# Spreading an attention's output projection over all heads, joining two norms into one, and giving half of a recurrence's products to TensorE

## Chip, cores and metric

One Trainium2 chip, all eight cores. Each core runs the same program on its own input; there is no traffic between them. The metric is the device time of the slowest core, in microseconds. A core has TensorE (matmuls, PE in the profile), VectorE (DVE), ScalarE (ACT), GpSimd (POOL) and SyncE (SP), which issues the DMAs. Each engine works through its own list in order and waits on semaphores.

## What is computed

Two sequences of 512 tokens, 256 features; four sublayers with a residual and a layer norm behind each:

```python
x = layernorm(x + attention_16_heads_of_16(x))              # weights given in fp4 steps
x = layernorm(x + L0_ffn(x))      # ln1 -> attention (16 heads of 128, RoPE, causal), + x; ln2 -> MoE (4 experts, top 2)
x = layernorm(x + L1_attn(x))     # rmsnorm -> in_proj, conv, then over time, for 512 channels and 16 states:
#   h = exp(dt * A) * h + (dt * u) * B;   y = sum(h * C) + D * u;   out = out_proj(y * silu(z)) + residual
x = layernorm(x + L1_ffn(x))      # MoE, 8 experts, top 2
```

A core computes one block of 128 tokens of one sequence (`out` is 128x256). It runs both attentions and the first MoE on all 512 tokens, then shifts its tokens so that its own block is the last, and for that block alone computes the recurrence's output and the last MoE.

## The kernel before

Five blocks of code follow one another: first attention (a), second attention (b, `with nc.Block()` at L581), MoE (m, L991), recurrence (c, L1211), last MoE (d, L1515). At the end of a block all engines wait for one another.

**Second attention.** 16 heads of 128, four row tiles each: 64 steps `s`, `h = s // 4`, `i = s % 4`. At step i the scores have `(i+1)*128` columns. Per step: TensorE `scores` (L648 to L651; three float32r products of high and low parts and the mask); VectorE the negated row maximum (L852); ScalarE exp (L785); VectorE the reciprocal of the row sum (L857) and the scaling of the probabilities (L860); TensorE `turn` (L659), LAG = 3 steps later, transposes them; ScalarE copies them to `prT` (L792). After step 3 `weigh(h-1)` (L669) multiplies with the values, and `out_head` (ScalarE, L763) adds a bias and writes `attT[:, h, :]`. Beside this runs the preparation of later heads: `project(h, c)` (L620 to L622; c = 0 queries, c = 1 keys) into a bank `xb_of(h, c)`; VectorE's `rotate` (L831, L835) reads it in three pieces into `b_part` and counts them in `b_parts`, six per head; GpSimd's `add_up` (L886) joins the parts, ScalarE's `split_head` (L770) rounds to the high part, GpSimd's `split_heads` (L894) takes the low one; `split_qk` and `split_v` do the same for weights. `values(i, c)` (L633 to L635) computes the values of two heads in two halves, `take_values` (ScalarE, L757) copies them. The banks: two for scores, two for turned probabilities, one for the weighed values, three (`xb`) for projections and values. The order on each engine is written out by hand (`ahead`, the table ROTATE, `add_up`).

The output projection `attT @ wo` is 64 matmuls (4 row tiles by 16 heads). Its accumulators are op = three xb banks and a scores bank, which come free only at the end: `out_project_early` puts 39 of them between the steps of the last two heads, the other 25 come after the last `weigh`. Then VectorE adds the residual (L869) and takes the norm's statistics tile by tile.

**Norms.** A norm is, per tile of 128 tokens, BATCH_NORM_STATS and AGGREGATE (L121, L123), variance plus eps (L115), GpSimd's power -0.5 (L148), and `norm_apply` (L139). Behind the first attention two norms follow one another (the sublayer's own and ln1), behind the MoE one norm, the shift (L1140, L1143), and in block c an RMS norm with ScalarE's squares (L1297) and L1371. `transpose_tokens` (L156) turns the result, `evac_act` and `evac_dve` scale it and split it into high and low parts.

**Recurrence.** For the last block only the state at its start and the states inside it are needed. 64 steps q (16 states n by 4 channel groups m): ScalarE `decay` (L1338) writes exp(A * reach), 128x512, to a ring of six banks; GpSimd `dbu = du * B` (L1501, 128x512); VectorE `arrive` (L1433) multiplies the past 384 columns with dbu and sums them, `scan` (L1441) runs over the last 128, `times_c` (L1450) multiplies by C; TensorE sums over the states by an identity matmul (L1281). B and C are spread over the partitions by a bf16 matmul (`spread_b`, L1269), copied by `copy_b` (L1332). The step sizes end in VectorE's `dt` (L1420) and `reach` (L1425) for four groups; ScalarE copies the last 128 columns of reach (L1349).

## Time and profile before

| | |
|---|---|
| median of 3 runs | 547.49 us (544.15 to 548.75) |
| the profiled execution | 546.61 us |
| its span on the slowest core | 544.8 us |
| second attention, first projection to the last output tile | 118.5 to 330.1 |
| recurrence, GpSimd's first to last product of 64 | 423.4 to 501.7 |

```profile
PE 411.3 (75%) x2276; PEld 285.8 (52%) x2276; DVE 372.4 (68%) x862; ACT 264.4 (49%) x627; POOL 230.0 (42%) x192
```

The span is that from the first to the last instruction; the execution has 1.8 us more around it. PE is TensorE's matmuls, PEld its weight loads, the percentages are shares of the span. PEclk in later rows is TensorE's granted clock as a share of 2.4 GHz. The shares are averages over stages with quite different limits, so each stage is read by itself. A row says engine, line, operation, output and inputs; in brackets the idle time ahead of the instruction and what ended it.

### The profile page before, as it was taken

What the parts mean: (1) busy time and instruction counts of PE and PEld (TensorE: products, weight loads), DVE (VectorE), ACT (ScalarE), POOL (GpSimd) and SP (SyncE); (2) the same over time, 40 slices, a digit from 0 to 9 for tenths busy, and PEclk for the clock granted to TensorE, in tenths of its full rate; (3) what the DMA queues carried; (4) which work ended last, traced back from release to release, by engine and by line L of the source; (5) the groups of instructions that cost most, each with busy time, mean ns of one, the idle gap of its engine ahead of it and who ended that gap; (6) DMA issues with size and microseconds to landing.
All of it is one profiled execution on the core that took longest, in us unless ns stands there. A gap on an engine that the chain in (4) does not pass through costs nothing. (4 is left out here: it accounts for less than half of the span.)

```text
span 544.8 us, 7272 instructions; the slowest of 8 cores (538.5 to 544.8 us)
## 1 busy us (share of the span) xinstructions
PE 411.3 (75%) x2276; PEld 285.8 (52%) x2276; DVE 372.4 (68%) x862; ACT 264.4 (49%) x627; POOL 230.0 (42%) x192
## 2 busy tenths in 40 slices
PE   3999998748889889889898996992772154454696
PEld 1565655536667667767676885791531011011354
DVE  0466566466969889898895323967479799889332
ACT  0667767113555666656654411531349456656121
POOL 1000000317676667766762000415004999998000
PEclk9989889958989999999999997796795555555699
DMA  6700000012331111021000002300890000000000
GB/s 168 221 2 2 1 2 1 1 49 69 101 113 51 37 49 40 20 77 40 1 1 2 2 0 47 108 1 5 240 336 18 1 1 2 0 1 0 1 0 10
DMA packets 16026, 24.77 MB, mean 45 GB/s; under 512 B 4431, under 2 KB 8531, under 8 KB 15732
## 3 DMA queue, kind: packets, MB, share of 16 engines
q1 hardware_dynamic: 15988, 24.32, 15.0%
q8 instruction: 18, 0.29, 0.2%
q14 instruction: 20, 0.16, 0.1%
HBM read 24.18 MB, written 0.13 MB: 45 GB/s over the span
## 5 line engine op out<-in xcount | busy, mean ns | idle before, releaser
L1501 POOL TENSOR_TENSOR c_dbu<-c_du,c_bs 128x512 f32<-128x512 f32 x64 | 78.4, 1262 | 0.0
L1281 PE MATMUL psum<-c_hc,ident 128*128 128x512 f32 x32 | 33.2, 1140 | 49.0 <-DVE c_hc L1450 49.0
L785 ACT ACTIVATE b_pr<-psum,b_nmax 128x128 f32<-128x128 f32 (+1 forms) x64 | 33.7, 527 | 55.7 <-DVE b_nmax L852 55.5
L886 POOL TENSOR_TENSOR b_qk<-b_part 128x512 f32<-128x512 f32 x32 | 43.3, 1353 | 39.3 <-DVE b_part L835 39.2
L860 DVE TENSOR_SCALAR b_pr<-b_pr,b_rsum 128x128 f32<-128x128 f32 (+1 forms) x64 | 48.2, 753 | 2.3
L835 DVE SCALAR_TENSOR_TENSOR b_part<-psum,b_bqk,b_rope 64x512 f32<-64x512 f32 x64 | 48.0, 750 | 2.1
L852 DVE TENSOR_REDUCE b_nmax<-psum 128x1 f32<-128x128 f32 (+1 forms) x64 | 31.3, 490 | 25.5 <-PE psum L651 24.2
L894 POOL TENSOR_TENSOR b_qk_l<-b_qk,b_qk_h 128x512 fp32r<-128x512 f32 x32 | 41.1, 1297 | 14.6 <-ACT b_qk_h L770 14.6
L1281 PEld LDWEIGHTS psum<-c_hc,ident 128*128 128x128 f32 x32 | 8.0, 312 | 70.0 <-DVE c_hc L1450 70.0
L543 POOL TENSOR_TENSOR b_wqk_l<-b_wqk,b_wqk_h 128x512 fp32r<-128x512 f32 x2 | 2.5, 1266 | 97.3 <-ACT b_wqk_h L452 97.3
L1433 DVE SCALAR_TENSOR_TENSOR psum<-psum,c_dbu 128x384 f32<-128x384 f32 x64 | 35.9, 560 | 10.2 <-ACT psum L1338 5.7
L1338 ACT ACTIVATE psum<-c_reach,c_nega 128x512 f32<-128x512 f32 x64 | 40.6, 682 | 1.1 <-DVE c_reach L1425 0.7
L501 DVE TENSOR_REDUCE a_nmax<-psum 128x2 f32<-128x256 f32 (+3 forms) x32 | 26.3, 821 | 21.4 <-PE psum L328 21.0
L620 PE MATMUL psum<-xh,b_wqk_h 128*128 128x512 f32 x64 | 29.2, 457 | 14.7 <-DVE b_part L835 11.6
L148 POOL TENSOR_TENSOR rstd<-var_eps,power 128x2 f32<-128x2 f32 (+1 forms) x12 | 8.5, 712 | 70.5 <-DVE var_eps L115 70.0
L441 ACT ACTIVATE a_pr<-psum,a_nmax 128x128 f32<-128x128 f32 (+3 forms) x64 | 33.1, 523 | 5.9 <-DVE a_nmax L501 5.4
L689 PE MATMUL psum<-b_wo,b_attT 128*128 128x256 f32 x128 | 29.8, 382 | 2.2 <-ACT b_attT L763 2.2
L1441 DVE TENSOR_TENSOR_SCAN psum<-psum,c_h,c_dbu 128x128 f32<-128x128 f32 x64 | 31.1, 486 | 0.0
L337 PE MATMUL psum<-ident,a_pr 128*128 128x128 f32 x160 | 26.3, 299 | 4.6 <-DVE a_prT L508 4.5
L659 PE MATMUL psum<-ident,b_pr 128*128 128x128 f32 x160 | 28.2, 275 | 0.0
L648 PE MATMUL psum<-b_qk_h 128*128 128x128 f32 (+1 forms) x64 | 25.9, 404 | 2.7 <-POOL b_qk_l L894 2.7
L831 DVE SCALAR_TENSOR_TENSOR b_part<-psum,b_bqk,b_rope 128x512 f32<-128x512 f32 x32 | 23.8, 743 | 5.5 <-PE psum L622 5.2
(249 smaller groups left out, 1154.0 us busy)
## 6 DMA issues: line engine op xcount, KB each, us to landing
b_wqk<-in_b_wqk SPq DMA_DIRECT2D x16, 256.0 KB, 2.9
d_up<-in_d_wup SPq DMA_DIRECT2D x8, 512.0 KB, 11.6
b_wv<-in_b_wv SPq DMA_DIRECT2D x8, 256.0 KB, 2.7
b_wo<-in_b_wo SPq DMA_DIRECT2D x1, 2048.0 KB, 10.8
d_dn<-in_d_wdn SPq DMA_DIRECT2D x8, 256.0 KB, 11.4
a_wqkv<-in_a_wqkv SPq DMA_DIRECT2D x4, 384.0 KB, 7.9
b_rope<-in_b_rope SPq DMA_DIRECT2D x1, 1024.0 KB, 8.7
m_up<-in_m_wup SPq DMA_DIRECT2D x4, 256.0 KB, 3.3
```

The costliest lines, as they stand in the source:

```text
L441: act.activation(pr[s % 6][:, 0:w], sc_of(u, n)[:, 0:w], ACT.Exp, bias=nmax[:, s:s + 1], scale=1.0, accum_out=ssum[:, s:s + 1]).then_inc(s ...
L785: act.activation(pr[s % (LAG + 1)][:, 0:w], sc[s % 2][:, 0:w], ACT.Exp, bias=nmax[:, s:s + 1], scale=1.0, accum_out=ssum[:, s:s + 1]).then ...
L835: ins = v.scalar_tensor_tensor(out=t[lo:lo + half_p, 1, :], in0=xb_of(h, c)[hi:hi + half_p, :], scalar=bqk[lo:lo + half_p, c, 1, h:h + 1], ...
L852: v.tensor_reduce(nmax[:, s:s + 1], sc[s % 2][:, 0:w], AX.X, ALU.max, negate=True).then_inc(sem("b_max"), 1)
L860: v.tensor_scalar(p, p, rsum[:, s - 1:s], None, ALU.mult).then_inc(sem("b_pr"), 1)
L886: pool.tensor_tensor(qk[c][:, :], part[c][:, 0, :], part[c][:, 1, :], ALU.add).then_inc(sem("b_qk"), 1)
L894: pool.tensor_tensor(qk_l[h % 2][c][:, :], qk[c][:, :], qk_h[h % 2][c][:, :].bitcast(F32), ALU.subtract).then_inc(sem("b_qk_lo"), 1)
L1281: pe.matmul(yacc[:, :], ident[:, :], hc[n % 2][:, :, :].rearrange("p m s -> p (m s)"), start=(n == 0), stop=(n == NS - 1)).then_inc(sem("c ...
L1338: act.activation(decayed(q)[:, :], reach[:, m, :], ACT.Exp, scale=nega[:, m, n:n + 1]).then_inc(sem("c_da"), 1)
L1433: v.scalar_tensor_tensor(out=e, in0=e, scalar=1.0, in1=dbu[n % 2][:, m, 0:PAST], op0=ALU.mult, op1=ALU.mult, accum_out=h0[:, q:q + 1]).the ...
L1441: v.tensor_tensor_scan(e, e, dbu[n % 2][:, m, LAST], h0[:, q:q + 1], ALU.mult, ALU.add).then_inc(sem("c_scan"), 1)
L1501: pool.tensor_tensor(dbu[n % 2][:, m, :], du[:, m, :], bs[n % 2][:, :], ALU.mult).then_inc(sem("c_dbu"), 1)
```

## The change

In the second attention there are now two projection banks (c = 0, c = 1), one bank of turned probabilities, and two banks `acc` that hold the four output tiles throughout; both are set to zero by a matmul with zero weights, and every output product accumulates (start=False). `attT` is three rotating buffers, and the four products of head h-2 stand in steps 0 to 2 of head h. `values` goes into xb[0] at step 2 of heads 1 to 14, after `scores`; `weigh` stands ahead of `turn` at step 3. Who scales the probabilities stays as it was (VectorE); ROTATE is one table for all heads. The wo DMA is issued at h = 2 instead of 4. `add_up` and `split_head` on GpSimd go one (h, c) at a time.

The norm pairs are one: with v the variance, the second factor is (v * (1 + eps) + eps * eps) ^ -0.5, computed beside the first by `norm_vars_twice` and `pool_rstd_twice`. After the first attention res is written after the evacuation. After the MoE the shift works tile by tile on the normed tokens, ScalarE writing the first term; the squares and L1371 go; the recurrence rebuilds the residual's last tile from row factors.

In the recurrence the products of channel groups 0 and 1 come from TensorE: `du` is transposed once, ScalarE builds a diagonal matrix of B per state (`spread_diag`, four 128x128 activations), and four float32 matmuls of 128 columns give one product in PSUM. Groups 2 and 3 stay on GpSimd, which also takes over the product with C, once per state (128x4x128). Decays go alternately to three banks and three SBUF tiles.

```diff
+        def norm_vars_twice(v, own, tiles):
+
+            own.sync()
+            v.tensor_scalar(twice[:, 0, tiles], mv[:, tiles, 1], EPS, None, ALU.add).then_inc(sem("var_twice"), 1)
+            v.tensor_scalar(twice[:, 1, tiles], mv[:, tiles, 1], 1.0 + EPS, EPS * EPS, ALU.mult,
+                            ALU.add).then_inc(sem("var_twice"), 1)
...
-                    norm_apply(v, own, 1, pre, res)
-                    own.sync()
-                    norm_stats_all(v, own, res)
-                    norm_apply(v, own, 3, res, nrm, sem("a_nrm"))
+                            norm_vars_twice(v, own, half(t // HT))
+                    norm_apply(v, own, 1, pre, nrm, sem("a_nrm"), by=twice[:, 1, :])
                     evac_dve(v, own, 0, sem("a_turn2"), ln1w, ln1b)
+                    norm_apply(v, own, 1, pre, res, sem("a_res"), by=twice[:, 0, :])
...
-                        if h == 4:
+                        if h == 2:
                             sp.dma_start(wo[:, :, :], a["b_wo"].rearrange("(h p) n -> p h n", p=P)).then_inc(sem("b_wo"), 16)
...
-                        if h % 2 == 1 and c == 0 and h > 3:
-                            pe.wait_ge(sem("b_val"), h - 1)
-                        elif h % 2 == 0 and c == 1 and h > 2:
+                    def project(h, c):
+                        pe.wait_ge(sem("b_wqk_lo"), h + 1)
+                        if c == 0 and h >= 4:
                             pe.wait_ge(sem("b_val"), h - 1)
                         elif h:
-                            pe.wait_ge(sem("b_parts"), 6 * (h - 1) + 3 * (2 - h % 2))
-
-                    def project(h, c):
-                        pe.wait_ge(sem("b_wqk_lo"), h + 1)
-                        wait_bank(h, c)
-                        x = xb_of(h, c)
+                            pe.wait_ge(sem("b_parts"), 6 * (h - 1) + 3 * (c + 1))
+                        x = xb[c]
...
                         if i:
-                            pe.wait_ge(sem("b_parts"), 12 * i + 6 + 3 * c)
+                            during = 2 * i - 1 + c
+                            if during + 2 < B_H:
+                                pe.wait_ge(sem("b_parts"), 6 * (during + 2) + 3)
+                            else:
+                                pe.wait_ge(sem("b_val"), 1 + during)
...
                     def turn(s):
                         pe.wait_ge(sem("b_pr"), s + 1)
-                        if s >= 2:
-                            pe.wait_ge(sem("b_prT"), s - 1)
+                        if s:
+                            pe.wait_ge(sem("b_prT"), s)
                         for j in range(s % NT + 1):
-                            ins = pe.transpose(tp[s % 2][:, j * P:(j + 1) * P], pr[s % (LAG + 1)][:, j * P:(j + 1) * P],
+                            ins = pe.transpose(tp[:, j * P:(j + 1) * P], pr[s % (LAG + 1)][:, j * P:(j + 1) * P],
                                                ident[:, :])
...
```
(Second attention, TensorE's order, VectorE's rotations, ScalarE and GpSimd:)
```diff
+                    def out_project(h, t):
+                        if t == 0:
+                            pe.wait_ge(sem("b_out"), h + 1)
+                        if t == 0 and h == 0:
+                            pe.wait_ge(sem("b_wo"), 16)
+                        pe.matmul(total(t), attT[h % 3][:, t * P:(t + 1) * P], wo[:, h, :],
+                                  start=False, stop=(h == B_H - 1 and t % 2 == 1)).then_inc(sem("b_oproj"), 1)
+
+                    pe.wait_ge(sem("b_none"), 1)
+                    for n in range(2):
+
+                        pe.matmul(acc[n][:, :], none_bf[:, :], ident_bf[:, :].unsqueeze(1).to_broadcast([P, NT, P]),
+                                  start=True, stop=False)
                     pe.wait_ge(sem("x_lo"), 2)
...
                     for s in range(B_STEPS):
                         h, i = s // NT, s % NT
                         scores(s)
-                        ahead(h, i)
-                        if s > FIRST:
-                            out_project_early(s - FIRST - 1)
+                        if i < 2 and h + 2 < B_H:
+                            project(h + 2, i)
+                        if i == 2 and 0 < h < B_H - 1:
+                            values((h + 1) // 2, 1 - h % 2)
+                        if i == NT - 1 and h:
+                            weigh(h - 1)
                         if s >= LAG:
                             turn(s - LAG)
-                        if i == NT - 1 and h:
-                            weigh(h - 1)
-                    for n in range(LAG):
-                        turn(B_STEPS - LAG + n)
-                        out_project_early(B_STEPS - FIRST - 1 + n)
+                        if h >= 2 and i < 3:
+                            for t in ((0, 1), (2,), (3,))[i]:
+                                out_project(h - 2, t)
+                    turn(B_STEPS - 3)
+                    turn(B_STEPS - 2)
+                    for t in range(NT):
+                        out_project(B_H - 2, t)
+                    turn(B_STEPS - 1)
                     weigh(B_H - 1)
...
                     def out_head(h):
                         act.wait_ge(sem("b_weighed"), h + 1)
-                        act.activation(attT[:, h, :], ob[:, :], ACT.Identity, bias=bv[:, h:h + 1]).then_inc(sem("b_out"), 1)
+                        if h >= 3:
+                            act.wait_ge(sem("b_oproj"), NT * (h - 2))
+                        act.activation(attT[h % 3][:, :], ob[:, :], ACT.Identity, bias=bv[:, h:h + 1]).then_inc(sem("b_out"), 1)
 
...
-                            split_head(h + 1, 1)
+                        if i < 2 and h + 1 < B_H:
+                            split_head(h + 1, i)
+                        if i == 1 and h % 2 == 1 and h < B_H - 1:
+                            split_v((h + 1) // 2)
                         if i == 2 and h + 3 < B_H:
                             split_qk(h + 3)
-                        if i == 2 and h % 2 == 0 and 0 < h < B_H:
-                            take_values(h // 2, 1)
-                        if i == 3 and h % 2 == 0 and h + 2 < B_H:
-                            split_v(h // 2 + 1)
+                        if i == 3 and 0 < h < B_H - 1:
+                            take_values((h + 1) // 2, 1 - h % 2)
...
-                    ROTATE = (((1, 1, 2),), (), ((2, 0, 0), (2, 0, 1)), ((2, 0, 2),)), \
-                             (((1, 1, 0), (1, 1, 1)), ((1, 1, 2), (2, 0, 0)), ((2, 0, 1), (2, 0, 2)), ((2, 1, 0), (2, 1, 1)))
+                    ROTATE = (((1, 1, 2),), ((2, 0, 0), (2, 0, 1)), ((2, 0, 2), (2, 1, 0)), ((2, 1, 1),))
...
                     v.wait_ge(sem("b_hb"), NT)
                     for t in range(NT):
-                        v.wait_ge(sem("b_oproj"), t + 1)
-                        v.tensor_tensor(pre[:, t, :], op[t][:, 0:D], pre[:, t, :], ALU.add).then_inc(sem("b_h"), 1)
+                        v.wait_ge(sem("b_oproj"), NT * (B_H - 1) + t // HT * HT + HT)
+                        v.tensor_tensor(pre[:, t, :], total(t), pre[:, t, :], ALU.add).then_inc(sem("b_h"), 1)
...
-                            split_heads(h + 1)
+                            add_up(h + 1, 1)
+                            split_head(h + 1, 0)
+                            split_head(h + 1, 1)
+                        if h % 2 == 1 and h < B_H - 1:
+                            split_v((h + 1) // 2)
                         if h + 3 < B_H:
                             split_qk(h + 3)
                         if h + 2 < B_H:
-                            if h % 2 == 0:
-                                split_v(h // 2 + 1)
-                            add_up(h + 2)
+                            add_up(h + 2, 0)
...
```
(Behind the MoE, and the recurrence on TensorE, ScalarE and GpSimd:)
```diff
+                    norm_apply(v, own, 5, acc, pre, sem("m_pre"), by=twice[:, 1, :])
+
+                    v.wait_ge(sem("m_kept"), 1)
+                    for t in range(1, NT):
+                        v.wait_ge(sem("m_kept"), t + 1)
+                        for n in range(1, t + 1):
+                            if n > 1:
+                                own.sync()
+                            ins = v.scalar_tensor_tensor(out=nrm[:, t, :], in0=pre[:, t - n, :], scalar=shift[:, n:n + 1],
+                                                         in1=nrm[:, t, :], op0=ALU.mult, op1=ALU.add)
+                            if n < t:
+                                own.mark(ins)
+                            else:
+                                ins.then_inc(sem("c_nrm"), 1)
 
                 @blk.gpsimd
...
+                    def drive(r):
+
+                        n, k = r // 2, r % 2
+                        pe.wait_ge(sem("c_diag"), n + 1)
+                        if n == 0:
+                            pe.wait_ge(sem("c_duT"), k + 1)
+                            if k:
+                                pe.wait_ge(sem("c_cs"), KI)
+                        if r >= 3:
+                            pe.wait_ge(sem("c_scan"), 2 * (r - 3) + 1)
+                        for j in range(NT):
+                            ins = pe.matmul(TURNED[r % 3][:, j * P:(j + 1) * P], duT[k][:, j * P:(j + 1) * P],
+                                            diag[n % 2][:, j, :], start=True, stop=True)
+                        ins.then_inc(sem("c_driven"), 1)
 
                     pe.wait_ge(sem("c_split"), 1)
                     spread_b(0)
...
-                        pe.matmul(yacc[:, :], ident[:, :], hc[n % 2][:, :, :].rearrange("p m s -> p (m s)"),
-                                  start=(n == 0), stop=(n == NS - 1)).then_inc(sem("c_sum"), 1)
+                    pe.wait_ge(sem("c_bT"), 1)
+                    turn_u(0, bank[0])
+                    pe.wait_ge(sem("c_bs"), 1)
+                    turn_u(1, bank[1])
+                    for n in range(NS + 2):
+                        if n < NS:
+                            drive(2 * n)
+                            if n == 0:
+                                spread_b(1)
+                            drive(2 * n + 1)
+                            if n + 2 < NS:
+                                spread_b(n + 2)
+                        if n >= 2:
+                            pe.wait_ge(sem("c_hc"), n - 1)
...
+                    def spread_diag(n):
+                        if n == 0:
+                            act.wait_ge(sem("c_bT"), 1)
+                        if n >= 2:
+                            act.wait_ge(sem("c_driven"), 2 * (n - 1))
+                        for j in range(NT):
+                            ins = act.activation(diag[n % 2][:, j, :], ident[:, :], ACT.Copy, scale=bT[:, j, n:n + 1])
+                        ins.then_inc(sem("c_diag"), 1)
...
                     copy_b(0)
+                    spread_diag(0)
                     act.wait_ge(sem("c_nega"), 1)
                     act.wait_ge(sem("c_gz"), 1)
+                    for m in range(KI):
+                        act.wait_ge(sem("c_dt"), m + 1)
+                        act.activation(reach[:, m, LAST], dt[:, m, LAST], ACT.Copy).then_inc(sem("c_reach_last"), 1)
+                        if m < 2:
+                            copy_u(m, bank[m])
                     for q in range(STEPS):
-                        n, m = q // KI, q % KI
...
+                    def drive(r):
+                        n, m = at(2 * r + 1)
                         pool.wait_ge(sem("c_bs"), n + 1)
                         if n == 0:
                             pool.wait_ge(sem("c_du"), m + 1)
+                        if r >= 4:
+                            pool.wait_ge(sem("c_scan"), 2 * (r - 4) + 2)
+                        pool.tensor_tensor(dbu[r % 4][:, :], du[:, m, :], bs[n % 2][:, :], ALU.mult).then_inc(sem("c_dbu"), 1)
+
+                    def times_c(n):
+                        pool.wait_ge(sem("c_scan"), KI * (n + 1))
+                        if n == 0:
+                            pool.wait_ge(sem("c_cs"), KI)
                         if n >= 2:
-                            pool.wait_ge(sem("c_scan"), q - 2 * KI + 1)
-                        pool.tensor_tensor(dbu[n % 2][:, m, :], du[:, m, :], bs[n % 2][:, :],
-                                           ALU.mult).then_inc(sem("c_dbu"), 1)
-                    pool_rstd(pool, 11, slice(0, 1))
+                            pool.wait_ge(sem("c_sum"), n - 1)
+                        pool.tensor_tensor(hc[n % 2][:, :, :], hs[n % 3][:, :, :],
+                                           cs[:, n * P:(n + 1) * P].unsqueeze(1).to_broadcast([P, KI, P]),
+                                           ALU.mult).then_inc(sem("c_hc"), 1)
+
...
```

## Rows read from the trace of the kernel before

**Rows 1.** Table of stretches: busy us and count per engine, granted clock, DMA share, GB/s.
```profile
262.50:285.00 22.50, 20.51 (x123) 16.28 (x122) 20.32 (x38) 13.47 (x36) 15.87 (x13) 1.00 0.00 1
...
450.00:500.00 50.00, 24.58 (x29) 6.37 (x29) 44.50 (x165) 32.16 (x54) 50.00 (x42) 0.50 0.00 1
```
**Rows 2.** Timeline, TensorE, second attention: instructions behind a gap (start, duration, what).
```profile
244.43 0.47 PE L620 MATMUL psum<-xh,b_wqk_h 128*128 128x512 f32 x1 [1.69 <-DVE b_part L835]
...
259.83 2.42 PE L669 MATMUL psum<-b_prT,b_val 128*128 128x512 f32 x8 [0.31 <-ACT b_prT L792]
...
266.38 0.47 PE L620 MATMUL psum<-xh,b_wqk_h 128*128 128x512 f32 x1 [1.69 <-DVE b_part L835]
```
**Rows 3.** Timeline, a step of the last head: scores, output products, maximum, scaling.
```profile
303.48 0.43 PE L648 MATMUL psum<-b_qk_h 128*128 128x384 f32 x1
...
304.16 1.95 PE L689 MATMUL psum<-b_wo,b_attT 128*128 128x256 f32 x8
304.37 0.56 DVE L852 TENSOR_REDUCE b_nmax<-psum 128x1 f32<-128x384 f32 x1 [1.90 <-PE psum L651]
...
305.03 0.35 DVE L860 TENSOR_SCALAR b_pr<-b_pr,b_rsum 128x256 f32<-128x256 f32 x1
```
**Rows 4.** Timeline, a GpSimd product and a scaling beside it; and the group of rotation pieces.
```profile
214.74 1.28 POOL L894 TENSOR_TENSOR b_qk_l<-b_qk,b_qk_h 128x512 fp32r<-128x512 f32 x1
...
214.77 1.40 DVE L860 TENSOR_SCALAR b_pr<-b_pr,b_rsum 128x256 f32<-128x256 f32 x1
...
L835 DVE SCALAR_TENSOR_TENSOR b_part<-psum,b_bqk,b_rope 64x512 f32<-64x512 f32 x64 | 48.0, 750 | 2.1
```
**Rows 5.** Timeline, the first scores of head 14 and the last output tile.
```profile
283.97 0.31 PE L648 MATMUL psum<-b_qk_h 128*128 128x128 f32 x1
...
330.10 0.42 DVE L869 TENSOR_TENSOR pre<-psum,pre 128x256 f32<-128x256 f32 x1 [4.08 <-PE psum L689]
```
**Rows 6.** Timeline, the norms behind the first attention and behind the MoE.
```profile
109.55 0.74 DVE L139 TENSOR_SCALAR res<-pre,mv,rstd 128x256 f32<-128x256 f32 x2 [0.27 <-POOL rstd L148]
...
113.87 0.73 DVE L139 TENSOR_SCALAR scratch<-res,mv,rstd 128x256 f32<-128x256 f32 x2 [0.26 <-POOL rstd L148]
...
375.76 2.33 DVE L1143 SCALAR_TENSOR_TENSOR res<-pre,shift,res 128x768 f32<-128x768 f32 x3
...
378.61 0.42 ACT L1297 ACTIVATE pre<-res 128x256 f32<-128x256 f32 x1 [11.62 <-PEq L991]
...
380.93 2.05 PE L156 MATMUL psum<-ident,scratch 128*128 128x128 f32 x8 [10.81 <-DVE scratch L1371]
```
**Rows 7.** GpSimd's products as a group, and the recurrence's start, one state and its end.
```profile
L1501 POOL TENSOR_TENSOR c_dbu<-c_du,c_bs 128x512 f32<-128x512 f32 x64 | 78.4, 1262 | 0.0
...
415.01 1.28 ACT L1338 ACT_TABLE_LOAD   x1
...
421.41 0.29 ACT L1349 ACTIVATE c_reach<-c_dt 128x128 f32<-128x128 f32 x1
...
434.57 0.60 ACT L1332 ACTIVATE c_bs<-psum 128x512 f32<-128x512 f32 x1 [3.09 <-PE psum L1269]
435.07 2.51 ACT L1338 ACTIVATE psum<-c_reach,c_nega 128x512 f32<-128x512 f32 x4
...
507.83 3.78 PE L1286 MATMUL psum<-c_wout,c_gz 128*128 128x256 f32 x8 [1.94 <-DVE c_gz L1467]
```
**Rows 8.** Table of stretches, TensorE alone: busy us and count, granted clock.
```profile
150.00:152.00 2.00, 0.60 (x4) 1.00 1.09 358
154.00:156.00 2.00, 2.00 (x12) 0.50 0.47 131
...
158.00:160.00 2.00, 2.00 (x15) 1.00 0.00 0
...
286.00:288.00 2.00, 0.69 (x7) 1.00 0.00 0
290.00:292.00 2.00, 2.00 (x13) 1.00 0.00 0
```

326 lines of the change are left out of this document (158 added, 168 removed).

## The prediction

> **What bounds the kernel now.** I read the table of stretches first: it shows which engine is full where. In the second attention TensorE is busy 20.5 of 22.5 us at full clock and VectorE 20.3; in the recurrence GpSimd is busy 50.0 of 50 and TensorE runs at clock 0.50 [rows 1]. Then the timeline of TensorE alone, for the gaps. A pair of heads takes 21.95 us (244.43 to 266.38), with gaps of 1.69 and 0.31: 19.95 us of work, 10.0 a head, in a period of 10.98 [rows 2]. So this stage is bound by TensorE's ordered work, with 1 us a head of waiting for VectorE. The recurrence is bound by GpSimd's 64 products, 78.4 us [rows 7]. The list of waits puts nothing larger on either path, and the chain that ended last covers only the last 30 us, so I argue by stage. A sum of profiled terms is made against the span of 544.8 us; the execution had 1.8 us around it (546.61), and lies 0.9 under the median of 547.49.
>
> **The order in the attention.** Per head, TensorE's list loses nothing and gains four output products: 1.95 us for 4 (8 instructions) [rows 3]. Work per head is 10.0 + 1.95 = 11.95. What decides is where the list now waits.
>
> *Values at step 2.* They are written to xb[0], so they wait for count 6(h+2)+3, the third piece of head h+2's first rotation. VectorE issues that piece in its own step 2, after its maximum over the scores that TensorE has just made. Behind the waiting values stand the turn, an output product and step 3. The chain from the start of the scores: 0.89 to VectorE's start (303.48 to 304.37), 0.66 to the scaling (305.03), 0.35 for it [rows 3], 0.75 for the rotation piece [rows 4], and 0.15 to TensorE (an estimate, from waits whose ends lie 0.1 to 0.2 apart): 2.80. The scores take 0.68 (303.48 to 304.16), so TensorE waits 2.1 when nothing disturbs. But the scaling of 256 columns beside a GpSimd product took 1.40 instead of 0.35 [rows 3, 4], which makes 3.2. Walking one head through the new orders, GpSimd starts its second split (1.3 us) about 0.7 us before that scaling wants to start, since both follow from ScalarE's work at step 1; the scaling then loses about 0.6. I take 2.75; bounds 2.1 and 3.2. Heads 1 to 13 have this wait.
>
> The row of 1.40 beside 0.35 is what decides between these bounds. The Trainium skill (SBUF — State Buffer, Who interferes with whom) says that VectorE in a two-port mode and GpSimd take a shared port pair as an exclusive lock for a whole instruction. The trace agrees: the 1.40 starts 0.03 behind a GpSimd product of 1.28. Were there no such lock, the wait would be 2.1 and the attention 12 x 0.65 = 8 us cheaper.
>
> *Projection at step 0.* From head 4 on project(h,0) waits for the copy of the values, which ScalarE makes at step 3 behind the copy of a turn that TensorE now issues last in step 3, behind the weighing. Turn to copy 0.2, 128 columns 0.3, values 0.6 (like the 0.60 of a 512-wide copy) [rows 7], semaphore 0.1: the projection can start 1.15 after the head starts, the scores are done at 0.41: a wait of 0.74. Bounds 0 and 0.9.
>
> The one bank for turned probabilities costs nothing: turn(s) comes over 2 us after turn(s-1), the copy needs 0.9. One period is 11.95 + 2.75 + 0.74 = 15.4. For heads 2 to 13: 12 x (15.4 - 10.98) = +53.0. Heads 0 and 1 have no output products and are held by VectorE's first rotations; head 1 has the new wait: +1.5. The two matmuls that zero the banks, 512 columns at half clock, +0.9. The 2 MB of wo start two heads earlier, ahead of wqk[3]; hidden behind head 0's rotations, at worst +2.
>
> *The end.* Before, head 14 starts at 283.97 and VectorE takes the last output tile at 330.10 [rows 5]: 46.1 us, of which 64 output products are 31. After: an instruction streaming 512 columns takes 1.95/8 = 0.24 [rows 3], so a projection's six, and the values' twelve of half that, 1.46 each. Head 14 is 10.0 - 2.9 (two projections) + 1.95 = 9.0; head 15, without values, 7.5; then a chain through one turned bank: out_head 0.9, copy 0.5, turn 0.24, four products 1.95, turn 0.36, copy 0.95, weighing 2.3, out_head 1.05, four products 1.95, sum 10.2. In all 26.7, so -19.4. But the norm's statistics now follow the last four products, two tiles at a time: 4 x 1.05 from 1 us before the end instead of 1.3 behind it: +2.1.
>
> **Joined norms.** First attention: the second norm's round goes, from 109.55 to 113.87: -4.3 [rows 6]. One more variance instruction +0.2, and the four res tiles (0.37 each) now stand last on VectorE, ahead of the end of the block, which all engines wait for: +1.5. Sum -2.6. Before the recurrence: TensorE's first transposition came 2.84 us after the shift's last instruction (375.76 + 2.33 = 378.09 to 380.93); of that the block's change is 0.5 (378.61) [rows 6]; -2.3. The shift becomes 6 instructions of 256 columns, some 0.4 each with their waits, and ScalarE's copies beside them: 2.5 + 0.2 in place of 3.1: -0.4 to -0.5. Sum -2.8. The small row factors and res (about 1.3 on VectorE) are hidden by the input projection at half clock; uncovered they cost 1.3.
>
> **Recurrence.** GpSimd: 32 + 16 products of 1.22 = 59 (plus a broadcast operand, unseen: bounds 59 and 64). VectorE loses the 64 products with C: 64 x 0.87 = 56. ScalarE: a 512-wide copy occupies 0.50 (434.57 to 435.07), four exponentials 2.44 [rows 7]; four new 128-wide scalings have no row of their own; the 128-wide copy took 0.29 [rows 7], back to back about 0.24, at most 0.34: 0.97 to 1.36. I take 0.97: 3.9 per state, bounds 3.9 and 4.3. ScalarE becomes the bound. Its start gets later: all four reach copies stand ahead of the first exponential, the last ends at 421.70, then the table load of 1.28, until now hidden at 415.01 [rows 7]: 423.0. From there 64 x 0.61 + 15 x 0.50 + 15 x 0.97 + 2.0 (C copies) = 63.1, and 2 until TensorE is fast: 488.1. Scan 1.2, last product 1.3, sum 1.2, gating 1.9: the output projection starts at 493.9 instead of 507.83 [rows 7]: -13.9. The extra transposition and copy ahead: +0.2.
>
> TensorE per state: 2 x 8 instructions of 2 passes over 128 columns, half the columns of an output product's (0.24 at full clock [rows 3], 3.78/8 = 0.47 at half, 507.83 [rows 7]): 16 x 0.12 = 1.9 or 16 x 0.235 = 3.8; the sum 1.0 or 1.9; the spreading of one pass over 512 columns 0.25 or 0.5. Together 3.2 or 6.2. At half it would be busy throughout, and behind such a stretch, 154 to 156, the clock stood at 1.00 from 158 [rows 8]; at full it has 80%. So I expect the high level (2.4 GHz), and the output projection at it: 3.78 becomes 2.0, -1.8.
>
> **Clock in the attention.** The new waits are 2.75 us. Behind 150 to 152, where TensorE was busy 0.60 of 2 us, the clock stood at 0.50 from 154 to 156; behind 286 to 288, busy 0.69 of 2, it stayed at 1.00 [rows 8]. A fall of some 3 us costs up to 1.5. Bounds 0 and 13 x 1.5 = 20; I take +4.
>
> Sum: -2.6 + 0.9 + 1.5 + 53.0 - 19.4 + 2.1 - 2.8 + 0.2 - 13.9 - 1.8 + 4 = +21.2. Span 566.0, execution 567.8: 568.
>
> **Rivals.**
> 1. *Faster: the bank is free in time.* If VectorE's third piece lands before the scores at step 2 end, a head costs its work, 11.95: 12 x 3.45 and head 1's 1.5 and the clock's 4 less: 568 - 41.4 - 5.5 = 521. The orders speak against it, since the piece stands behind the maximum over those very scores. It decides at a head of 14.0 us: below, the whole is faster. 0.12, with the cases in between that end under -1%.
> 2. *Short waits.* Scaling undisturbed and values copied in time: 11.95 + 2.1 = 14.05, 12 x 1.35 = 16 and the clock's 4 less: 548. GpSimd's schedule would have to drift. 0.12.
> 3. *The clock falls in every head*: 16 more, 584. Against it: the gap that left the clock at 1.00 [rows 8]. 0.17.
> 4. *TensorE stays at half in the recurrence*: 16 x 6.2 = 99 instead of 64, and the -1.8 gone: 604. Against it: the rise at 158 [rows 8]. 0.06.
> 5. *Forecast*, 0.53: 568, its own range 556 to 578.
>
> Range for 8 in 10: 542 to 588, which reaches to rivals 2 and 3 and leaves out rivals 1 and 4. A change of under 1% (5.5 us) can't be told from none. Faster by over 1% 0.13, within 1% 0.10, slower 0.77: the forecast, rivals 3 and 4 and a part of rival 2.
>
> **What would show it.** Right: TensorE's wait ahead of the values, put down to VectorE's rotation, of 2 to 3 us, 13 times; another of about 0.7 ahead of the projection, put down to ScalarE's value copy; a head period near 15.4; VectorE's busy share falling to two thirds; 27 us from head 14 to the last product; the stretch from the first exponential to the last at 65 us with clock 1.00 and ScalarE over 90% busy. Wrong: a head period under 14, or a recurrence at clock 0.50.

## The result and the profile after

| | before | after |
|---|---|---|
| median | 547.12 us | 590.44 us |
| ratio, with its 95% interval | | 1.080 (1.075 to 1.085) |
| span of the profiled execution | 544.8 us | 587.9 us |
| cores, shortest to longest span | | 577.8 to 587.9 us |

Slower by 43 us, where +21 were predicted: the sign was right and the time lies just outside the range of 542 to 588. In some executions the cores of one die show a lower clock and take longer; every time and median here is of executions without that. The page of the changed kernel, its first part, answers to the row shown under "Time and profile before".

```profile
PE 450.6 (77%) x2546; PEld 332.2 (56%) x2546; DVE 348.7 (59%) x793; ACT 287.3 (49%) x690; POOL 208.9 (36%) x173
```

TensorE is busy 39 us longer, VectorE and GpSimd 24 and 21 us less, mostly by the products that the recurrence moved. None of these shares explains 43 us; the stretches do.

**Where the 43 us are.** I cut both traces at the same seven events and compared the lengths of the eight stretches, each trace on its slowest core (core 2 before, core 5 after). The starts that are not among the rows ahead of the prediction (timeline of the kernel before, TensorE and VectorE: first scores of heads 0 and 2, the MoE's router, VectorE's first work on the convolution):

```profile
130.17 0.33 PE L648 MATMUL psum<-b_qk_h 128*128 128x128 f32 x1 [0.82 <-POOL b_qk_l L894]
...
152.47 0.33 PE L648 MATMUL psum<-b_qk_h 128*128 128x128 f32 x1 [1.87 <-POOL b_qk_l L894]
...
336.70 3.54 PE L1003 MATMUL psum<-m_wr,scratch 128*128 128x4 f32 x16 [3.17 <-PEq L581]
...
392.01 0.87 DVE L1376 TENSOR_SCALAR c_dtap<-ident,c_cw 128x128 f32<-128x128 f32 x4 [6.53 <-DMA c_wout<-in_c_wout]
```

The same events in the changed kernel (head 14 begins at 349.73), with the first exponential and the output projection of the recurrence:

```profile
126.99 0.33 PE L659 MATMUL psum<-b_qk_h 128*128 128x128 f32 x1 [1.44 <-POOL b_qk_l L876]
...
154.74 0.31 PE L659 MATMUL psum<-b_qk_h 128*128 128x128 f32 x1
...
349.73 0.31 PE L659 MATMUL psum<-b_qk_h 128*128 128x128 f32 x1
...
388.53 3.55 PE L991 MATMUL psum<-m_wr,scratch 128*128 128x4 f32 x16 [3.07 <-PEq L594]
...
445.27 0.87 DVE L1444 TENSOR_SCALAR c_dtap<-ident,c_cw 128x128 f32<-128x128 f32 x4 [8.42 <-DMA c_wout<-in_c_wout]
...
476.45 0.72 ACT L1403 ACTIVATE c_decays<-c_reach,c_nega 128x512 f32<-128x512 f32 x1
...
550.21 3.78 PE L1332 MATMUL psum<-c_wout,c_gz 128*128 128x256 f32 x8 [1.94 <-DVE c_gz L1527]
```

| stretch | before | after | measured | predicted |
|---|---|---|---|---|
| to the first scores | 130.2 | 127.0 | -3.2 | -1.7 |
| heads 0 and 1 | 22.3 | 27.8 | +5.5 | +1.5 |
| heads 2 to 13 | 131.5 | 195.0 | +63.5 | +57.0 (53.0 and the clock's 4) |
| head 14 to the router | 52.7 | 38.8 | -13.9 | -17.3 |
| router to the convolution | 55.3 | 56.7 | +1.4 | -2.8 |
| convolution to the first exponential | 24.3 | 31.2 | +6.9 | +6.9 |
| first exponential to output projection | 91.5 | 73.8 | -17.8 | -20.6 |
| from there to the end | 37.0 | 37.7 | +0.7 | -1.8 |
| sum | 544.8 | 587.9 | +43.1 | +21.2 |

A difference of 1 or 2 us in one stretch is not told from nothing here. In the code ahead of the change, which is the same in both kernels, the last statistics of the first attention start at 107.80 before and 106.75 after, and on the other cores of the two executions anywhere from 101.2 to 105.9; so 1.05 of the -3.2 in the first row lies ahead of the change, and -2.1 behind it.

**A head.** The list of waits of TensorE from 150 to 330 shows three kinds ahead of matmuls (total us, times, longest):

```profile
PE psum L644 <- DVE b_part L820: 14.6, 6, 2.4
PE psum L644 <- POOL b_wv_l L888: 13.4, 5, 2.7
PE psum L627 <- ACT b_val L744: 6.5, 11, 0.6
```

The wait ahead of the values (L644) is there in every head. In even heads it is put down to VectorE's rotation, 2.43 us, as forecast; in odd heads to GpSimd's low part of the value weights, 2.69 us, which no step had named. In head 11 (timeline, VectorE and GpSimd) the piece that frees the bank ends at 309.04 and the weights at 309.38:

```profile
308.06 1.32 POOL L888 TENSOR_TENSOR b_wv_l<-b_wv,b_wv_h 128x512 fp32r<-128x512 f32 x1
308.29 0.75 DVE L820 SCALAR_TENSOR_TENSOR b_part<-psum,b_bqk,b_rope 64x512 f32<-64x512 f32 x1
```

So in odd heads a further bank alone would not have taken this wait away: the values stand too early for their weights as well. The projection waits 0.59 for the value copy. Timeline, TensorE: the starts of heads 10 to 13, then the values of head 11:

```profile
284.71 0.31 PE L659 MATMUL psum<-b_qk_h 128*128 128x128 f32 x1
...
299.62 0.31 PE L659 MATMUL psum<-b_qk_h 128*128 128x128 f32 x1
...
309.44 0.38 PE L644 MATMUL psum<-b_wv_h,xh 128*128 128x256 f32 x1 [2.69 <-POOL b_wv_l L888]
309.66 0.29 PE L645 MATMUL psum<-b_wv_l,xh 128*128 128x256 f32 x1
...
311.16 0.41 PE L644 MATMUL psum<-b_wv_h,xh 128*128 128x256 f32 x1
311.38 0.41 PE L645 MATMUL psum<-b_wv_l,xh 128*128 128x256 f32 x1
...
316.43 0.31 PE L659 MATMUL psum<-b_qk_h 128*128 128x128 f32 x1
...
332.93 0.31 PE L659 MATMUL psum<-b_qk_h 128*128 128x128 f32 x1
```

Head 10 takes 14.91 us, head 11 16.81, head 12 16.50, with almost the same waits. What differs is seen in the values: behind the wait they start 0.12 us apart and end 0.22 apart, half the speed. The table of stretches gives head 10 and head 11 (PE, PEld, DVE, ACT, POOL busy, granted clock):

```profile
284.70:299.60 14.90, 11.88 (x69) 9.53 (x68) 9.18 (x19) 6.79 (x17) 5.84 (x5) 1.00 0.02 6
299.60:316.40 16.80, 13.52 (x68) 11.07 (x67) 9.11 (x19) 7.82 (x19) 8.00 (x7) 0.90 0.10 33
```

Head 10 is 11.88 of work and 3.02 of waiting, at 1.00; head 11 has 13.52 for the same work at 0.90. Of the twelve heads three stayed near 15 (heads 2, 5 and 10), nine took 16.5 to 16.8. The prediction had 15.4 and 0.3 for the clock. It is not the luck of one core: on each of the eight cores of this execution nine of the twelve heads take 16.5 to 16.8, and the twelve together 194.9 to 195.0. Only which heads stay short differs (2, 6 and 10 on five cores, 4, 9 and 13 on two), and no run shows what decides it.

**The recurrence.** One state on ScalarE (timeline), and TensorE's clock (table of stretches, TensorE alone: busy us, clock):

```profile
515.94 0.59 ACT L1378 ACTIVATE c_bs<-psum 128x512 f32<-128x512 f32 x1
516.41 0.69 ACT L1403 ACTIVATE psum<-c_reach,c_nega 128x512 f32<-128x512 f32 x1
517.03 0.72 ACT L1403 ACTIVATE c_decays<-c_reach,c_nega 128x512 f32<-128x512 f32 x1
517.64 1.28 ACT L1386 ACTIVATE c_diag<-ident,c_bT 128x128 f32<-128x128 f32 x4
518.82 0.69 ACT L1403 ACTIVATE psum<-c_reach,c_nega 128x512 f32<-128x512 f32 x1
519.43 0.72 ACT L1403 ACTIVATE c_decays<-c_reach,c_nega 128x512 f32<-128x512 f32 x1
520.04 0.59 ACT L1378 ACTIVATE c_bs<-psum 128x512 f32<-128x512 f32 x1
```
```profile
490.00:540.00 50.00, 37.78 (x231) 1.00 0.00 1
540.00:550.00 10.00, 5.62 (x20) 0.77 0.00 0
550.00:560.00 10.00, 6.37 (x16) 0.50 0.00 1
```

A state takes 4.10 (515.94 to 520.04), ScalarE without a gap; the four scalings take 1.18 of it (517.64 to 518.82), not 0.97. TensorE runs at 1.00 until 540 and falls when only sums are left.

### The profile page after: what moved, and what is told of

It is laid out like the page before. It is cut to its first block and busy times, and to the rows that moved or that the text cites. A ratio compares the mean times of both kernels' runs of the same rounds, so it can differ in the third digit from the quotient of the medians.

```text
span 587.9 us, 7765 instructions; the slowest of 8 cores (577.8 to 587.9 us)
## 1 busy us (share of the span) xinstructions
PE 450.6 (77%) x2546; PEld 332.2 (56%) x2546; DVE 348.7 (59%) x793; ACT 287.3 (49%) x690; POOL 208.9 (36%) x173
## 5 line engine op out<-in xcount | busy, mean ns | idle before, releaser
L876 POOL TENSOR_TENSOR b_qk_l<-b_qk,b_qk_h 128x512 fp32r<-128x512 f32 x32 | 40.8, 1278 | 29.5 <-ACT b_qk_h L759 29.3
L1304 PEld LDWEIGHTS psum<-c_diag,c_duT 128*128 128x128 f32 x256 | 32.4, 204 | 31.0 <-ACT c_diag L1386 24.8
L1304 PE MATMUL psum<-c_diag,c_duT 128*128 128x128 f32 x256 | 35.3, 294 | 19.0 <-ACT c_diag L1386 13.6
L644 PE MATMUL psum<-b_wv_h,xh 128*128 128x256 f32 x64 | 20.7, 324 | 33.3 <-POOL b_wv_l L888 18.7
L1560 POOL TENSOR_TENSOR c_dbu<-c_du,c_bs 128x512 f32<-128x512 f32 x32 | 40.3, 1278 | 7.3 <-ACT c_bs L1378 6.5
L844 DVE TENSOR_SCALAR b_pr<-b_pr,b_rsum 128x128 f32<-128x128 f32 (+1 forms) x64 | 41.3, 645 | 2.3
L689 PE MATMUL psum<-b_wo,b_attT 128*128 128x256 f32 x128 | 39.0, 415 | 2.7 <-ACT b_attT L752 2.7
L882 POOL TENSOR_TENSOR b_wqk_l<-b_wqk,b_wqk_h 128x512 fp32r<-128x512 f32 x14 | 17.8, 1269 | 56.3 <-ACT b_wqk_h L733 56.3
L783 ACT ACTIVATE b_prT<-psum 128x128 f32<-128x128 f32 (+3 forms) x32 | 14.0, 437 | 48.1 <-PE psum L670 48.1
L558 POOL TENSOR_TENSOR b_wqk_l<-b_wqk,b_wqk_h 128x512 fp32r<-128x512 f32 x2 | 2.5, 1266 | 96.3 <-ACT b_wqk_h L469 96.3
L783 ACT ACTIVATE scratch<-psum 128x128 f32<-128x128 f32 (+3 forms) x32 | 14.0, 438 | 43.1 <-PE psum L670 43.1
L644 PEld LDWEIGHTS psum<-b_wv_h,xh 128*128 128x128 f32 x64 | 13.4, 209 | 35.0 <-POOL b_wv_l L888 19.7
```

What stands on the lines that cost most here:

```text
L644: pe.matmul(dst, x_h, wv_h[:, kt, :], start=(kt == 0), stop=False)
L689: pe.matmul(total(t), attT[h % 3][:, t * P:(t + 1) * P], wo[:, h, :], start=False, stop=(h == B_H - 1 and t % 2 == 1)).then_inc(sem("b_opr ...
L844: v.tensor_scalar(p, p, rsum[:, s - 1:s], None, ALU.mult).then_inc(sem("b_pr"), 1)
L876: pool.tensor_tensor(qk_l[h % 2][c][:, :], qk[c][:, :], qk_h[h % 2][c][:, :].bitcast(F32), ALU.subtract).then_inc(sem("b_qk_lo"), 1)
L1304: ins = pe.matmul(TURNED[r % 3][:, j * P:(j + 1) * P], duT[k][:, j * P:(j + 1) * P], diag[n % 2][:, j, :], start=True, stop=True)
L1560: pool.tensor_tensor(dbu[r % 4][:, :], du[:, m, :], bs[n % 2][:, :], ALU.mult).then_inc(sem("c_dbu"), 1)
```

## The experiments

Theory: values at step 2, into the one bank they can use, make the list wait 2.4 to 2.7 us a head, and the clock falls behind this wait in most heads, some 1.6 us each time. Rivals: the long heads have another cause than the clock; or the engines beside TensorE hold the period.

**e1: the wait filled.**

```diff
                         if i == 2 and 0 < h < B_H - 1:
+                            for k in range(10):
+                                pe.matmul(acc[k % 2][:, :], none_bf[:, :],
+                                          ident_bf[:, :].unsqueeze(1).to_broadcast([P, NT, P]), start=False, stop=False)
                             values((h + 1) // 2, 1 - h % 2)
```


> The changed kernel, with ten matmuls by zero weights (bf16, 512 columns, 0.21 us each at full clock) put on TensorE's list ahead of the values at step 2 of heads 1 to 14; they add zero to the accumulating banks, and 2.1 us of them fit into the wait of 2.4 to 2.7 us. Theory A (the wait itself costs little more than its length, and the clock that falls behind it costs the rest: heads 2 to 13 take 14.9 us where it stays up and 16.5 to 16.8 where it falls): clock 1.00 through the attention, period 14.9 to 15.2, heads 2 to 13 in 180 us in place of 195, the whole 590 - 16 = 574. Theory B (the long heads have another cause, such as banks or memory shared with other engines): the period stays at 16.6 and the whole at 590 or above. Should TensorE not be idle while it waits but late for another reason, the ten come on top: 14 x 2.1 = 29 more, 620.

Measured: 574.6 us, ratio 1.052 (1.048 to 1.055). Timeline, then table of stretches, TensorE:

```profile
310.67 2.32 PE L711 MATMUL psum<-ident_bf,b_none 128*128 128x512 bf16 x10
313.27 0.36 PE L644 MATMUL psum<-b_wv_h,xh 128*128 128x256 f32 x1 [0.28 <-DVE b_part L824]
```
```profile
153.20:333.80 180.60, 168.65 (x915) 1.00 0.08 26
```

Ten more matmuls a head, and the whole is 15.8 us faster, though in head 14, which has no such wait, they cost 2.1 (12.22 in place of 10.15). Heads 2 to 13 take 180.6 in place of 195.0, head 1 1.9 less: the clock costs 14.4 + 1.9 = 16.3. The rest of heads 2 to 13, 180.6 - 131.5 = +49.1, is work and waits. Of the wait, 0.28 to 0.5 us are left behind the ten.

**e2 and e3: the values elsewhere.** e2 puts them at step 3 ahead of the weighing, e3 behind it; ScalarE takes them ahead of its copy of the turn. The diff is e2's; in e3 the two new lines stand below the weighing.

```diff
-                        if i == 2 and 0 < h < B_H - 1:
-                            values((h + 1) // 2, 1 - h % 2)
+                        if i == 3 and 0 < h < B_H - 1:
+                            values((h + 1) // 2, 1 - h % 2)
                         if i == NT - 1 and h:
                             weigh(h - 1)
```


> The changed kernel, with the values of a head moved from step 2 to step 3, behind the scores and ahead of the weighing, and ScalarE's copy of them ahead of its copy of the turn. Theory A (one projection bank, freed 2.4 to 2.7 us behind the scores of step 2, holds the whole list): the turn (0.6), two output products (0.25) and the scores of step 3 (0.9) now stand in front of that wait, so 0.7 to 0.9 of it are left; the values are copied during the weighing (2.4), so the 0.6 ahead of the projection goes. Period 11.9 + 0.8 = 12.7 at a clock that mostly stays up: 12 x (16.25 - 12.7) = -43 for heads 2 to 13, -3 for head 1: 545. Rival B (the engines that prepare heads, VectorE at 20 of 22 us in the kernel before, hold the period whatever TensorE's order is): the wait comes back elsewhere, at a period of 14 or more, 565 or above.

> As the run before, but the values stand behind the weighing of step 3 and ahead of the turn. Theory A: no wait ahead of the values at all (the bank has been free for 1.5 us), but the copy of the values (0.1 + 0.6) is covered by only the turn of 128 columns and the next scores (0.2 + 0.45), so some 0.1 to 0.3 is left ahead of the projection: period 12.1 to 12.3, 540. If a wait of 0.8 ahead of the values (the run before) and none here both come out as said, the cause is the bank's release and its place. Rival B: as in the run before, 565 or above.

Measured: e2 542.3 us, ratio 0.992 (0.989 to 0.994); e3 538.7 us, 0.983 (0.979 to 0.988). The list of waits of e2, then that of e3, TensorE, 150 to 330 (the first lines; behind them stand waits of up to 0.9 us for copies of turned probabilities and of heads, many of them in the last two heads):

```profile
PE psum L644 <- POOL b_wv_l L888: 6.4, 6, 1.1
PE psum L644 <- DVE b_part L820: 4.8, 6, 0.8
```
```profile
PE psum L627 <- ACT b_val L744: 3.7, 12, 0.3
```

Periods 12.49 and 12.79 by turns in e2, 12.36 in e3, both at clock 1.00 from 160 to 290: waits of 0.8 to 1.1 did not bring it down. The engines beside TensorE keep pace, so the rival falls. The same work in e3's order is 52 us faster (590.4 - 538.7). No run gave the attention a bank back with the values left at step 2, so what the bank alone is worth stays open.

**e4 and e7: parts alone.** e4 is the changed kernel with the old attention, e7 the kernel before with the new recurrence (both are blocks put in place of one another, without other edits than the counts and waits that the norms need).

> The changed kernel with the whole second attention of the kernel before (its banks, orders and output projection), the joined norms and the new recurrence kept. If the parts are independent: the trace gives head 1 +5.6, heads 2 to 13 +63.5, head 14 to the router -13.9, in all +55.2 for the attention, so 590.4 - 55.2 = 535, 2% faster than the kernel before. If norms and recurrence bring nothing by themselves (their gain being only the later start of something else), 545 or more. A theory that the attention's loss has to do with the joined norms would put it above 545 as well.

> The kernel before with the new recurrence alone (its old norms, shift and attention kept). From the trace: the first exponential comes 6.9 us later relative to the convolution's start, first exponential to output projection takes 73.8 in place of 91.5, the rest after it +0.7: -10.1, so 547.1 - 10.1 = 537. With the run that kept the norms and the recurrence but had the old attention at 534.2, the joined norms would then be worth 3: all of it from behind the first attention. If the norms ahead of the recurrence had gained their 2.8 as well, this run would be at 540.

Measured: e4 533.4 us, 0.977 (0.973 to 0.981); e7 535.9 us, 0.979 (0.978 to 0.980). The attention alone is worth 590.4 - 533.4 = +57.0, the recurrence -11.4. The norms have 533.4 - 535.9 = -2.5 left, hardly more than the interval of e4 (2 us either way) can tell from nothing. The trace of e4 shows where it comes from: from the last statistics of the first attention to the first scores it takes 19.73 us (104.64 to 124.37) where the kernel before takes 22.37 (107.80 to 130.17). So the first joined norm gives 2.6, as forecast, and the second nothing that can be seen.

**e5: the loads of block c first.**

```diff
+                    sp.wait_ge(sem("c_loaded"), SSM_SMALL)
                     sp.dma_start(d_wr[:, :, :], a["d_wr"].rearrange("(k p) e -> p k e", p=P)).then_inc(sem("d_small"), 16)
```


> The changed kernel, with SyncE waiting for the eight loads of block c's own constants before it issues the seventeen loads of the last MoE's weights (6 MB, which until now share the DMA engines with them). The trace: VectorE's first work of the convolution starts 14.2 us after block c begins in both kernels (392.0 and 445.3), put down to the last of those eight loads, though the norms ahead of it got 2.5 us shorter. Theory A (the loads set the start of the convolution, and so the joined norm there gained nothing): without the competing loads the eight land earlier, VectorE starts up to 5 us earlier (then the input projection on TensorE holds it), and the whole goes to 586 or 585. Rival B (the norms and the transposition set the start, the load is there just in time): no change, 590.

Measured: two executions, 585.8 and 587.4 us, some 4 below the changed kernel. Timeline, VectorE:

```profile
442.06 0.88 DVE L1445 TENSOR_SCALAR c_dtap<-ident,c_cw 128x128 f32<-128x128 f32 x4 [5.33 <-DMA c_wout<-in_c_wout]
```

3.2 us earlier, still waiting for a load. So the convolution starts when its constants land, 13.4 us after block c begins (378.58 to 392.01) in the kernel before and 14.0 after (431.29 to 445.27), whatever the norm in front does. From the first of these loads to the convolution the cores differ: 9.6 to 13.5 us before, 9.9 to 14.0 after, and 9.4 to 12.0 in e5. The Trainium skill (DMA: Bandwidth & Descriptors, Rules for kernel authors) advises to issue a load early and wait for it late; the trace agrees, by what it costs not to: these eight are issued when the block begins, and VectorE stood idle for them for 6.5, 8.4 and 5.3 us (before, after, e5).

**e6: fewer diagonals.** ScalarE makes two of the sixteen sets of diagonals, and TensorE uses them for all states. The kernel so leaves out the right B for half the channels.

```diff
-                        if q % KI == 2 and n + 1 < NS:
+                        if q % KI == 2 and n + 1 < 2:
                             spread_diag(n + 1)
```


> The changed kernel, but ScalarE makes only the first two of the sixteen sets of diagonal matrices, and TensorE uses them for all states; this leaves out the right B for half the channels, and takes 1.17 us per state off ScalarE. Theory A (ScalarE is the bound of the recurrence, 4.10 us per state at a busy share of 100%): GpSimd is next, with 2 x 1.25 + 1.28 = 3.78 per state and hardly a gap, so 14 states gain 0.3 each: -4.5, 586, and ScalarE's busy share falls to 3/4. Rival B (the chain from the diagonals over TensorE to VectorE holds the period): the diagonals are there at once, VectorE's 4 x 0.86 = 3.4 would be left, and with it up to -9, 581. If GpSimd held it already: 590.

Measured: two executions, 584.7 and 583.8 us, 6 less. Table of stretches (PE, PEld, DVE, ACT, POOL busy, clock):

```profile
490.00:530.00 40.00, 34.19 (x209) 24.67 (x208) 38.84 (x136) 35.05 (x57) 40.00 (x33) 1.00 0.00 1
```

GpSimd is now full, at 3.69 a state (from one product with C to the next, 499.56 to 503.25), VectorE has 97%. So ScalarE was the bound, as said, and the 3.78 expected of GpSimd were 3.69; rival B, at 3.4 a state, did not come. Taking more off ScalarE alone is worth no more than these 6 us.

**e8: a busy tail.** Bf16 matmuls of 512 columns into the bank that B was spread in, 4, 8 and 9 ahead of the last two sums and the output projection. The diff shows the nine; the others are of the same form.

```diff
+                    for k in range(9):
+                        pe.matmul(bb[:, :], ident_bf[:, :], ident_bf[:, :].unsqueeze(1).to_broadcast([P, NT, P]),
+                                  start=True, stop=True)
                     pe.wait_ge(sem("c_y"), 1)
```


> The changed kernel, with 4, 8 and 9 bf16 matmuls of 512 columns (0.21 us each at full clock) into a free bank, ahead of the last but one sum, the last sum and the output projection of the recurrence, in waits of 0.85, 1.79 and 1.94 us. Theory A (TensorE's clock falls in those waits; it stood at 1.00 until 540 and at 0.77 and 0.50 in the next two stretches of ten): the last sum takes 1.0 in place of 2.1 and the output projection 2.0 in place of 3.8, -2.9, and a little more in the last MoE's first products if the clock lasts till then: 587. Rival B (the clock falls for another reason): the same times, 590 to 591.

Measured: 586.9 us, 1.073 (1.071 to 1.074), -3.5. The output projection is at full clock:

```profile
548.70 1.99 PE L1343 MATMUL psum<-c_wout,c_gz 128*128 128x256 f32 x8
```

**e9 and e10: both attentions at their best.** Both have e5's and e8's edits. e9 adds e3's order, and in the last two heads the four products stand at steps 1 and 2; e10 adds the old attention.

> The spread output projection at its best: the changed kernel with the values behind the weighing, the last MoE's loads behind block c's own, the tail of the recurrence kept busy, and in the last two heads the four output products in steps 1 and 2 (2 + 2) in place of 2, 1, 1 in steps 0 to 2, where two waits of 0.95 stood ahead of them. If the gains are independent: 539.0 - 3.8 (loads) - 3.3 (tail) - 1.5 (end) = 530.4. If some of them hide one another, 533 or more.

> The old attention at its best beside it: the run with the old attention, plus the later loads and the busy tail. Independent: 534.2 - 3.8 - 3.3 = 527.1. The old list has 11.0 us a head and 46 at the end, the reordered new one 12.4 a head and some 27 at the end: 12 x 1.4 = 17 against 14 to 17, so the two kernels should lie within 5 us of each other, the old attention ahead; a spread projection ahead would mean that its lighter end has been underrated.

Measured: e9 532.7 us, 0.976 (0.973 to 0.979); e10 530.6 us, 0.971 (0.967 to 0.975). Both are faster than the kernel before and than the changed one. Each is 2 to 4 us above what was expected; the intervals of the two overlap, so which order of the output projection is better stays open. In e9 the reordered end gave 1.1 against e3 (28.7 in place of 29.8 from head 14 to the last product), not 1.5: with no projections between them the turns wait 0.48 for the one bank. And e3, without e5's edit, already took only 54.6 us from the router to the convolution, so that e9's 54.3 gained little by it.

## Why the prediction missed, step by step

**The clock in the attention: the step that failed.** "Bounds 0 and 13 x 1.5 = 20; I take +4." It cost 16.3 (e1), near the upper bound: it fell in nine of twelve heads, 1.6 us each. I had one row of each kind, a stretch with a long gap behind which the clock fell and one where it stayed [rows 8], took the second as the rule and priced two or three falls. The gap behind that second row (timeline of the kernel before) was as long as the waits to come:

```profile
288.88 1.32 PE L689 MATMUL psum<-b_wo,b_attT 128*128 128x256 f32 x5 [2.19 <-ACT b_attT L763]
```

The gap of the first row was shorter, 1.87 us (row of 152.47 above), and the clock fell all the same, so the length of the gap could not sort the two. Among the new waits, nearly all alike, a quarter left the clock up; one gap had given no rate. This was rival 3, "the clock falls in every head", 584, with a chance of 0.17. With those 12.3 us put right the sum would be +33.5, 580.

**The wait ahead of the values: mechanism right, size a little high.** Forecast 2.75, measured 2.43 and 2.69 by turns; ahead of the projection 0.74 forecast, 0.59 measured; work 11.95 and 11.88. A head at full clock is 14.9 to 15.2, not 15.4: +49.1 in place of +53.0. The scaling beside a GpSimd product took 0.81 where 0.35 is usual (225.94 in the trace after), a loss of 0.46 against the 0.6 assumed. The Trainium skill (SBUF — State Buffer, Who interferes with whom) has this as a lock on a shared port pair; the trace agrees here too. Rivals 1 and 2 (free in time, short waits) did not occur in any head. Of the 13 waits that were to be put down to VectorE's rotation, 6 were; in the 7 odd heads GpSimd's weights came last, by 0.3 us.

**Head 1.** +1.5 forecast for heads 0 and 1, +5.5 measured, 1.9 of it the clock. TensorE waits 1.18, 2.26 and 2.62 us in head 1, where before it waited 1.59 and 1.87. In the timeline GpSimd's four additions of the bias (138.29, 3.08 us) now lie in that head's first half, with a part of head 2 queued behind them, and VectorE's scalings beside GpSimd's products take 1.31, 1.03 and 0.76. I had left those additions out. No run took them away, so this cause is read, not shown.

**The end.** 26.7 forecast from head 14 to the last product, 29.5 measured (349.73 to 379.23). Heads 14 and 15 took 10.15 and 9.08, not 9.0 and 7.5, and the chain behind them 10.3 for 10.2. The missed part:

```profile
351.79 1.13 PE L689 MATMUL psum<-b_wo,b_attT 128*128 128x256 f32 x4 [0.95 <-ACT b_attT L752]
...
361.93 1.13 PE L689 MATMUL psum<-b_wo,b_attT 128*128 128x256 f32 x4 [0.94 <-ACT b_attT L752]
```

The first output product of a head needs ScalarE's copy of the head weighed just before. A projection covers it everywhere but in the last two heads, where I took the projections out of the sum and forgot what they had hidden. The norm's statistics: +2.1 forecast, +2.65 measured.

**The norm ahead of the recurrence: the wrong bound.** -2.8 forecast, +1.4 measured. I followed TensorE's transposition; VectorE, which starts the convolution, waits for loads (row of 392.01). TensorE's first transposition did come 1.4 us earlier behind the router (42.8 in place of 44.2), and that went into the wait, which grew from 6.53 to 8.42. The block began, and so the loads were issued, 0.9 us later (42.8 in place of 41.9), and they took 0.5 longer. The sign of the 1.4 is not shown: over the eight cores the stretch is 51.5 to 55.4 before and 51.6 to 56.7 after. That the forecast gain did not arrive is. The idle time ahead of that row, 6.53 us for a DMA, was in the trace before.

**The recurrence.** The later start was met to 0.1 us (+6.9). ScalarE is the bound (e6); a state is 4.10 for 3.9, inside the bounds of 3.9 to 4.3, because a 128-wide scaling takes 0.29 and not 0.24: 15 x 0.2 = 3.0, against 2.8 missing. TensorE ran at the high clock, as forecast, but not to the end: the last sum (2.08 us, where the one before took 1.12) and the output projection were at half, so the -1.8 did not come. The argument (at half clock TensorE would be busy throughout) holds for the states, not for the waits of 0.85, 1.79 and 1.94 us behind the last one (timeline, TensorE; the third is in the row of 550.21):

```profile
543.27 1.12 PE L1327 MATMUL psum<-c_hc,ident 128*128 128x512 f32 x2 [0.85 <-POOL c_hc L1568]
...
546.20 2.08 PE L1327 MATMUL psum<-c_hc,ident 128*128 128x512 f32 x2 [1.79 <-POOL c_hc L1568]
```

In the forecast of the start the terms behind 488.1 add up to 493.7, not 493.9, a slip of 0.2.

**What came as said:** a wait ahead of the values in every head, the half microsecond ahead of the projection, ScalarE full in the recurrence. The sum was +21.2, and the misses are the clock 12.3, heads 0 and 1 2.1 beside it, the end 3.4, the second norm 4.2, the recurrence 2.8, the tail 2.5, less 3.9 for the waits and 1.5 for the start, of which 1.05 lies ahead of the change.

## What to carry to other kernels

An accumulator that lives through a whole stage costs a working bank, and its price can be a wait where two uses of the remaining bank follow each other. Look for what else the waiting work needs (here its weights, in every other head). One shift in the order (e3) took both waits away, here 52 us. Price a wait on TensorE with the clock behind it: 2.4 to 2.7 us of waiting cost 1.6 more in three heads of four, and matmuls that add zero, put into the wait, got that back. Before a shortened chain is credited, look for what the next engine waits for besides, a load above all, and when work is taken out, for what it had covered.

## What the hardware showed that was not expected

- A wait of 2.4 to 2.7 us once in 15 us lowered TensorE's granted clock from 2.4 to 1.2 GHz in nine of twelve heads, and not in three with the same waits; it came back before the head ended. This was so on all eight cores. Waits of 0.8 to 1.1 in a period of 12.6 did not (e2, clock 1.00 from 155 to 305). In the kernel before a single wait of 1.87 lowered it (152.47; half speed from 154.11 on), and one of 2.19 did not (288.88).
- The clock fell in the midst of busy work, behind the wait's end: in head 11 the values start 0.12 us apart at 309.66 and are 0.21 apart from 309.90 on; in head 4 they start at 196.00 and slow down at 197.22.
- GpSimd's product with a broadcast operand took 1.28 us, like the 1.28 of one without; the bounds had allowed for 5 us more in all.
